# Gather indices copied eight tiles at once, one turn ahead, in two stages of a graph network

**Profiler page.** The page is one execution under the profiler, slowest core; times in us unless marked ns, Lnnn a source line. Parts: engine busy times, 40 slices in busy tenths (PEclk is TensorE's granted clock), DMA queues, the critical chain, the costliest instruction groups (busy, mean ns, idle before and its releaser), DMA issues. The chain is left out here.

```text
span 5705.7 us, 112355 instructions
## 1 busy us (share of the span) xinstructions
PE 4672.2 (82%) x30391; PEld 3600.7 (63%) x30417; DVE 4268.8 (75%) x8799; ACT 1589.9 (28%) x3428; POOL 3088.1 (54%) x3105
## 2 busy tenths in 40 slices
PE   1888888988898695999998999999999992477767
PEld 0344444444444594988888888888888882255632
DVE  4688888888888554878877878787877886677641
ACT  0211112222222242444444444444444440000000
POOL 2577777777777001777777777777777771000000
PEclk9899999999999696999999999999999996688869
DMA  1111111111112253433222222222222222344325
GB/s 37 55 17 29 29 39 40 51 50 51 55 58 39 80 202 79 76 71 71 74 73 71 71 74 74 71 71 71 76 71 71 74 74 59 103 119 113 108 97 199
DMA packets 305261, 420.05 MB, mean 74 GB/s; under 512 B 68429, under 2 KB 198669, under 8 KB 295486
## 3 DMA queue, kind: packets, MB, share of 16 engines
q1 hardware_dynamic: 225982, 311.56, 17.1%
q0 software_dynamic: 79232, 107.90, 10.2%
HBM read 311.35 MB, written 107.88 MB: 73 GB/s over the span
## 5 line engine op out<-in xcount | busy, mean ns | idle before, releaser
L1351 PE MATMUL ps<-area 128*128 128x512 bf16 (+5 forms) x9520 | 1915.5, 342 | 310.5 <-DVE area L978 95.9
L1351 PEld LDWEIGHTS ps<-area 128*128 128x128 bf16 (+1 forms) x9545 | 1000.4, 135 | 1056.2 <-DVE area L1278 169.3
L622 POOL DMA_INDIRECT area<-d_xw,area x880 | 1149.0, 1306 | 414.5 <-DVE r_area L985 207.3
L1355 PE MATMUL ps<-ident,area 128*128 128x128 f32 (+1 forms) x4681 | 694.9, 280 | 447.5 <-DVE area L1080 258.5
L654 POOL DMA_INDIRECT area<-d_q,area x784 | 860.6, 1098 | 337.9 <-POOL area L650 153.9
L1080 DVE TENSOR_TENSOR area<-area 128x640 f32<-128x640 f32 x784 | 642.1, 819 | 449.4 <-DMA area<-d_x,area 417.4
L977 DVE TENSOR_SCALAR area<-area,srcc_t 128x3125 bf16<-128x3125 f16 x880 | 918.2, 1043 | 76.4 <-PEq L1404 45.9
L1351 PE MATMUL ps<-c_a,xh 128*128 128x256 f32 x3920 | 974.6, 283 | 0.0
L736 ACT ACTIVATE xh<-ps 128x640 fp32r<-128x640 f32 x784 | 552.9, 705 | 1424.4 <-PE ps L1355 1343.5
L644 POOL DMA_INDIRECT area<-d_x,area x784 | 752.6, 960 | 339.4 <-issue 185.1
L1355 PEld LDWEIGHTS ps<-ident,area 128*128 128x128 f32 (+1 forms) x4681 | 545.9, 145 | 492.8 <-DVE area L1080 295.9
(11 more groups left out here) (290 smaller groups left out, 5428.1 us busy)
## 6 DMA issues: line engine op xcount, KB each, us to landing
area<-d_adj SPq DMA_DIRECT2D x50, 1562.5 KB, 6.5
area<-d_v SPq DMA_DIRECT2D x220, 256.0 KB, 2.7
d_v<-area SPq DMA_DIRECT2D x197, 256.0 KB
area<-in_edge_attr SPq DMA_DIRECT2D x392, 128.0 KB, 2.9
d_adj<-area SPq DMA_DIRECT2D x25, 1562.5 KB
area<-d_xw,area POOLq DMA_INDIRECT x880, 3.0
area<-d_x,area POOLq DMA_INDIRECT x784, 2.4
area<-d_q,area POOLq DMA_INDIRECT x784, 2.9
```

The source lines that it names most:

```text
L622: pool.indirect_dma_start(out=p3_msg[j * U + k], out_offset=None, in_=d_xw, in_offset=bass.IndirectOffsetOnAxis(ap=p3_idx[j][:, k:k + 1], ...
L1351: return nc.tensor.matmul(out, lhsT, rhs, start=start, stop=stop, **kw)
L1355: return nc.tensor.transpose(out, in_, ident[0:k, 0:k])
```

**Timings so far.**

- time, median of 3 runs: 5699.78 us (5693.59 to 5709.43)
- profiled execution: its time, its span: 5707.43 us, 5705.7 us
- busy: TensorE matmul (PE): 4672.2 us (82%)
- busy: VectorE (DVE): 4268.8 us (75%)
- busy: GpSimd (POOL): 3088.1 us (54%)
- busy: ScalarE (ACT): 1589.9 us (28%)
- 880 gathers from d_xw on GpSimd: 1149.0 us, mean 1306 ns
- 784 gathers from d_x on GpSimd: 752.6 us, mean 960 ns
- 784 gathers from d_q on GpSimd: 860.6 us, mean 1098 ns

**Reference program.**

```python
# layer 0: relational messages; the kernel also builds the adjacency matrix in this stage
XW = jnp.einsum('nf,rfo->rno', X, W)
msg = XW[etype, src] * A[:, None]
Y = jax.ops.segment_sum(msg, dst, num_segments=X.shape[0])
...
# layer 2: per edge, a tensor product of gathered features, and attention logits
q = (tfn_features @ Wq).reshape(n, H, DQK)
x_dst = tfn_features[edge_dst]
...
k = tensor_product(x_dst, edge_sh, wk, Cqk).reshape(-1, H, DQK)
v = tensor_product(x_dst, edge_sh, wv, Cv).reshape(-1, H, DV)
attn = jnp.einsum('ehd,ehd->eh', q[edge_src], k)
```

**Patch.** The index buffers hold eight columns instead of four. The copy for the next turn is issued ahead of the last gather of a turn, into the other of two buffers, and the wait for it stands ahead of the first gather of the next turn. In the adjacency stage the wait for four free message buffers at the head of each half turn is gone; the wait for one of them ahead of each gather stays. In the edge stage both loops are unrolled by two turns, and the last two turns stand behind the loop.

```diff
@@ -259,7 +259,7 @@
 
 
         c = Cut()
-        p3_idx = [c.take(U, dt=i32) for _ in range(2)]
+        p3_idx = [c.take(2 * U, dt=i32) for _ in range(2)]
         p3_msg = [c.take(D) for _ in range(2 * U)]
         p3_iota = c.take(N, dt=f16)
         p3_ohs = [c.take(N, dt=bf16) for _ in range(U)]
@@ -292,8 +292,8 @@
         p8_b1 = c.take(1)
         p8_w2 = c.take(2 * OK)
         p8_b2 = c.take(2 * OK, rows=64)
-        p8_xidx = [c.take(U, dt=i32) for _ in range(2)]
-        p8_qidx = [c.take(U, dt=i32) for _ in range(2)]
+        p8_xidx = [c.take(G, dt=i32) for _ in range(2)]
+        p8_qidx = [c.take(G, dt=i32) for _ in range(2)]
         p8_att = [c.take(U * P) for _ in range(2)]
         p8_sh = c.take(NT * S10)
         p8_xg = [c.take(D) for _ in range(G)]
@@ -609,19 +609,24 @@
                            allow_small_or_imprecise_dtypes=True)
             barrier(pool, 2)
 
-            with pool.Fori(0, NB // 2) as b2:
-                for j in range(2):
-                    pool.wait_ge(S("oh3"), b2 * (2 * U) + (j + 1) * U)
-                    hold(pool)
-                    nc.gpsimd.tensor_copy(p3_idx[j], xwi_t[:, ds(b2 * (2 * U) + j * U, U)]).then_inc(S("idx3"), 1)
-                    pool.wait_ge(S("idx3"), b2 * 2 + j + 1)
-                    hold(pool)
-                    for k in range(U):
-                        pool.wait_ge(S("oh3"), b2 * (2 * U) + (j * U + k + 1))
+            def slot_indices(buf, n):
+                nc.gpsimd.tensor_copy(p3_idx[buf], xwi_t[:, ds(n * 2 * U, 2 * U)]).then_inc(S("idx3"), 1)
+
+            nc.gpsimd.tensor_copy(p3_idx[0], xwi_t[:, 0:2 * U]).then_inc(S("idx3"), 1)
+            with pool.Fori(0, NB // 4) as b4:
+                for r in range(2):
+                    b2 = b4 * 2 + r
+                    for k in range(2 * U):
+                        pool.wait_ge(S("oh3"), b2 * (2 * U) + (k + 1))
                         hold(pool)
-                        pool.indirect_dma_start(out=p3_msg[j * U + k], out_offset=None, in_=d_xw,
-                                                in_offset=bass.IndirectOffsetOnAxis(ap=p3_idx[j][:, k:k + 1], axis=0)
-                                                ).then_inc(S(f"g_x{j * U + k}"), 16)
+                        if k == 2 * U - 1:
+                            slot_indices(1 - r, b2 + 1)
+                        if k == 0:
+                            pool.wait_ge(S("idx3"), b2 + 1)
+                            hold(pool)
+                        pool.indirect_dma_start(out=p3_msg[k], out_offset=None, in_=d_xw,
+                                                in_offset=bass.IndirectOffsetOnAxis(ap=p3_idx[r][:, k:k + 1], axis=0)
+                                                ).then_inc(S(f"g_x{k}"), 16)
             barrier(pool, 3)
 
             pool.wait_ge(S("sc_max"), 1)
@@ -632,29 +637,33 @@
             barrier(pool, 5)
             barrier(pool, 6)
 
-            with pool.Fori(0, NIT) as it:
+            def edge_gathers(it, r, last):
+                pool.wait_ge(S("idx8"), it * 2 + 2)
+                hold(pool)
                 for h in range(2):
-
                     pool.wait_ge(S("xs_made"), it * G + (h + 1) * U)
-                    hold(pool)
-                    nc.gpsimd.tensor_copy(p8_xidx[h], src_t[:, ds(it * G + h * U, U)]).then_inc(S("idx8"), 1)
-                    pool.wait_ge(S("idx8"), it * 4 + (h * 2 + 1))
                     hold(pool)
                     for j in range(h * U, (h + 1) * U):
                         pool.indirect_dma_start(out=p8_xg[j], out_offset=None, in_=d_x,
-                                                in_offset=bass.IndirectOffsetOnAxis(
-                                                    ap=p8_xidx[h][:, j % U:j % U + 1], axis=0)
+                                                in_offset=bass.IndirectOffsetOnAxis(ap=p8_xidx[r][:, j:j + 1], axis=0)
                                                 ).then_inc(S(f"g_x{j}"), 16)
                     pool.wait_ge(S("q_used"), it * G + (h + 1) * U)
                     hold(pool)
-                    nc.gpsimd.tensor_copy(p8_qidx[h], dst_t[:, ds(it * G + h * U, U)]).then_inc(S("idx8"), 1)
-                    pool.wait_ge(S("idx8"), it * 4 + (h * 2 + 2))
-                    hold(pool)
                     for j in range(h * U, (h + 1) * U):
+                        if j == G - 1 and not last:
+                            nc.gpsimd.tensor_copy(p8_xidx[1 - r], src_t[:, ds(it * G + G, G)]).then_inc(S("idx8"), 1)
+                            nc.gpsimd.tensor_copy(p8_qidx[1 - r], dst_t[:, ds(it * G + G, G)]).then_inc(S("idx8"), 1)
                         pool.indirect_dma_start(out=p8_qg[j], out_offset=None, in_=d_q,
-                                                in_offset=bass.IndirectOffsetOnAxis(
-                                                    ap=p8_qidx[h][:, j % U:j % U + 1], axis=0)
+                                                in_offset=bass.IndirectOffsetOnAxis(ap=p8_qidx[r][:, j:j + 1], axis=0)
                                                 ).then_inc(S(f"g_q{j}"), 16)
+
+            nc.gpsimd.tensor_copy(p8_xidx[0], src_t[:, 0:G]).then_inc(S("idx8"), 1)
+            nc.gpsimd.tensor_copy(p8_qidx[0], dst_t[:, 0:G]).then_inc(S("idx8"), 1)
+            with pool.Fori(0, NIT // 2 - 1) as i2:
+                for r in range(2):
+                    edge_gathers(i2 * 2 + r, r, False)
+            edge_gathers(NIT - 2, 0, False)
+            edge_gathers(NIT - 1, 1, True)
             for n in range(7, 11):
                 barrier(pool, n)
 
```

**Outcome.** Change in run time: -6.5%.

The changed kernel took 5336.15 us (median of four runs, 5313.35 to 5338.68) against 5698.67 us before, a ratio of 0.9353 with a 95% interval of 0.9324 to 0.9382. The profiled execution of the changed kernel is the shortest of its four (5313.35 us, span 5311.6 us); the other three took 5334.75 to 5338.68 us.

The account below looks back on a forecast made before the run. GpSimd was taken to bound both changed stages, with TensorE setting the end after the change. Savings of 80 us (adjacency, 880 tiles) and 180 us (edge, 784 tiles), together 260 us, gave 5440 us, range 5370 to 5540.

Parts of the forecast that it names:

- The main cause: Both changed stages: GpSimd bounds them; without copy waits and half the copies it needs 1370 us, not 1550, and 2035, not 2300.
- Waits in the adjacency stage: Adjacency window: 193.2 us ahead of first gathers, 0.95 for each of 204 copies, are the copy's completion, though the trace names VectorE.
- TensorE sets the end after the change: Both stages: once GpSimd is relieved, TensorE limits the gain, to 75 us in the adjacency and 165 us in the edge window.
- TensorE's recorded idle time as the upper bound of the gain: Edge window saves at most 206.3 us; adjacency window little more than 84.8 us, as 58.1 us behind evictions stay.
- the reserve: Edge window: only 165 of at most 206.3 us taken as gain, because GpSimd's new floor lies close to TensorE's.
- The copies' own time: GpSimd in the edge window: making half of the copies saves about 90 us.
- The way to the slower side: GpSimd shares something with a denser VectorE; edge gathers stretch to 1306 ns, adjacency gain is eaten: about 5830 us; slower 0.03.

**Why the prediction was right in its cause and too small in its size.**

**The main cause, forecast and shown.** GpSimd's own time for each turn bounded both stages, and in it the wait of a gather for the index copy made just ahead of it. The prediction took this from GpSimd's rows, which fill both windows, and from the engines that wait behind it. The first half of that argument is weak: GpSimd's rows fill the edge window of the changed kernel too (some 2106 us in 2100 us), where GpSimd is no longer the limit. The runs show it. Before the change a first gather stood 0.79 us behind its copy in the edge stage, four times for each eight tiles, and 0.95 us in the adjacency stage, twice for each eight. With these waits hidden but with as many edge copies as before, the edge stage took 2236.0 us, against 2484.7 before and 2221.2 with the whole change: 248.7 of 263.5 us come from hiding the wait, 14.8 from making half as many copies. With one wait of 0.94 us put back into each turn of eight tiles, and nothing else in that stage, the edge stage went up to 2283.6 us and VectorE waited for gathered x again.

**Waits in the adjacency stage: right.** The trace of before names VectorE as what ended the 0.95 us ahead of first gathers, and the prediction read them as the copy's completion. A copy of eight in the same turn, with one such wait for eight tiles, gave 1585.4 us, against 1668.2 before and 1544.3 with the copy ahead. Putting back the old wait for four free message buffers left TensorE's idle time where the change had brought it (85.1 and 87.4 us, 177.3 before), so the earlier start of the gathers is not the cause.

**TensorE sets the end after the change: right in the edge stage, in part in the other.** With no copies in the loops at all the edge stage took 2221.0 us, after 2221.2 us in the changed kernel, and TensorE was idle for 5.9 us in both. In the adjacency stage of the changed kernel TensorE goes from one tile to the next in its own 1.54 us (at most 1.57) in 565 of 877 steps; in 246 steps it takes more than that and up to 1.70 us, close to the 1.63 us at which VectorE makes its one-hots.

**The step that failed: TensorE's recorded idle time as the upper bound of the gain.** The prediction said that the edge window could save at most the 206.3 us that TensorE stands idle ahead of its transposes, and the adjacency window little more than the 84.8 us in which TensorE waits for VectorE. Scaled to whole stages these bounds are 223 us (206.3 x 784 / 725) and 91 us (84.8 x 880 / 817). The stages saved 263.5 and 123.9 us. The split is in the view by stretch: TensorE's idle time fell by 215.0 us in the edge stage (220.9 to 5.9) and by 89.9 us in the adjacency stage (177.3 to 87.4), about as much as the bounds allowed, and its *busy* time fell by 48.6 and 34.0 us as well, for the same matmuls. The busy time follows the stalls in the other runs too, for the same 18,424 matmuls of the edge stage at a granted clock of 1.00: 2261.7 us with that stage put back as it was, 2237.5 us with one wait for each turn, 2215.1 us with no copies. (The figure of the adjacency stage is less firm. It compares two traces with a granted clock of 0.98; three kernels that left TensorE as little idle time there, at 0.97, had 8 to 15 us more busy time.) A stall so costs more than the idle time that is recorded for it. The starts of the transposes show one. The kernel before:

```profile
3301.90 0.77 PE L1355 MATMUL ps<-ident,area 128*128 128x128 f32 x5 [1.46 <-DVE area L1080]
3304.65 0.71 PE L1355 MATMUL ps<-ident,area 128*128 128x128 f32 x5
3307.37 0.71 PE L1355 MATMUL ps<-ident,area 128*128 128x128 f32 x5
3310.07 0.71 PE L1355 MATMUL ps<-ident,area 128*128 128x128 f32 x5
...
3314.25 0.77 PE L1355 MATMUL ps<-ident,area 128*128 128x128 f32 x5 [0.86 <-DVE area L1080]
```

The changed kernel:

```profile
3301.04 0.71 PE L1364 MATMUL ps<-ident,area 128*128 128x128 f32 x5
3303.75 0.71 PE L1364 MATMUL ps<-ident,area 128*128 128x128 f32 x5
3306.45 0.71 PE L1364 MATMUL ps<-ident,area 128*128 128x128 f32 x5
3309.64 0.71 PE L1364 MATMUL ps<-ident,area 128*128 128x128 f32 x5
3312.33 0.71 PE L1364 MATMUL ps<-ident,area 128*128 128x128 f32 x5
```

Four tiles took 12.35 us with the stall and take 11.29 us without it, 1.06 us less, where 0.86 us of idle time are recorded. The kernel before shows the stall-free pitch of three tiles in four already, 2.70 to 2.75 us from one transpose to the next; the fourth, in which the hidden layer's matmuls lie too, coincides with the stall there, and only the changed kernel shows its 3.19 us. Two halves of 11.29 us make 22.6 us for a turn of eight tiles, 2213 us for 98 turns, and the stage came to 2221.2. The pitch, and not the idle time, is what gives the size.

Why the record is short shows best in the adjacency stage. Here are two tiles of the changed kernel, the first at VectorE's pitch of 1.63 us, the second at TensorE's own 1.54 us:

```profile
712.40 1.49 PE L1360 MATMUL ps<-area 128*128 128x512 bf16 x7
713.73 0.36 PE L1360 MATMUL ps<-r_area 128*128 128x256 f32 x1
714.03 1.49 PE L1360 MATMUL ps<-area 128*128 128x512 bf16 x7
...
1007.94 1.49 PE L1360 MATMUL ps<-area 128*128 128x512 bf16 x7
1009.28 0.36 PE L1360 MATMUL ps<-r_area 128*128 128x256 f32 x1
1009.48 1.49 PE L1360 MATMUL ps<-area 128*128 128x512 bf16 x7
```

The slower tile shows no idle time either. Its seven matmuls start 0.30 us after the single one ahead of them (714.03 after 713.73), those of the faster tile 0.20 us after it (1009.48 after 1009.28). The record of that single matmul lasts 0.36 us and covers both, so a wait of up to 0.16 us, as an estimate from these rows, counts as busy. The Trainium skill, "Perfetto Trace Analysis", Per-engine timelines, says that the end of a TensorE instruction in a profile is computed from its size rather than observed. The records that overlap, and the busy time that fell by 48.6 us for 18,424 unchanged matmuls, fit that, though no run here shows the true ends.

**A second, smaller miss: the reserve.** The prediction took 165 of the 206.3 us in the edge window, because GpSimd's new time for a turn would lie close to TensorE's. Nothing had to be held back: TensorE's idle time went down to 5.9 us. GpSimd has more slack than its rows say, as twice as many copies, hidden, cost only 14.8 us.

**The copies' own time: saved on GpSimd, worth little to the stage.** The prediction counted some 90 us of copies saved on GpSimd in the edge window. Before the change the copies there took 181.2 us for some 725 tiles, the 114.0 us of the one kind and 67.2 us of the other:

```profile
L640 POOL COPY area<-src_t 128x4 int32 x181 | 67.2, 371 | 1.0
```

In the changed kernel they took 49.9 + 16.7 = 66.6 us for 744 tiles, so on GpSimd the saving was somewhat over 90 us. But GpSimd's time stops counting where TensorE sets the pace: making half as many copies brought the stage 14.8 us.

**The sum.** 80 + 180 us were forecast, 123.9 + 263.5 us came in the profiled execution. That one is the shortest of four; by medians the gain is 362 us, still above the 330 us that the lower end of the range allowed. Of the 127 us that the sum lacks against the profiled stages, some 83 are the busy time that fell and some 45 the reserve.

**The way to the slower side: seen, but weak.** Gathers of x in the edge stage did become longer beside a denser VectorE, 1030 ns in the mean after 953 ns, and those of q 1117 after 1103; far from the 1306 ns that would have made the kernel slower.

**What to carry to other kernels.**

A short copy that feeds the next instruction of the same engine through a semaphore costs its wait, here 0.79 to 0.95 us, more than its 0.2 to 0.6 us of work; make it one item earlier, into another buffer, and the number of copies hardly matters once another engine sets the pace. A low busy share (54% of the span here) does not clear an engine. That its instructions and its own fixed gaps fill a stage doesn't convict it either: in the edge stage GpSimd's still did after the change, when taking out all copies changed nothing. What told before the change was the chain behind it, VectorE waiting for the gathered rows and TensorE for VectorE. For the gain, take the pitch of the next limiting engine in a stretch without stalls, as far as the trace has one for every kind of tile: its recorded idle time is too small a bound.

**What the runs showed of the hardware that was not expected.**

A gather is tied to VectorE's instructions, and its duration takes up slack that the trace then shows nowhere else. The changed kernel in the adjacency stage, VectorE and GpSimd in the order of time:

```profile
1516.06 1.32 POOL L627 DMA_INDIRECT area<-d_xw,area  x1 [0.30 <-issue]
1516.24 1.03 DVE L986 TENSOR_SCALAR area<-area,srcc_t 128x3125 bf16<-128x3125 f16 x1
...
1517.69 1.33 POOL L627 DMA_INDIRECT area<-d_xw,area  x1 [0.30 <-issue]
1517.87 1.03 DVE L986 TENSOR_SCALAR area<-area,srcc_t 128x3125 bf16<-128x3125 f16 x1
...
1532.27 0.94 POOL L627 DMA_INDIRECT area<-d_xw,area  x1 [0.31 <-issue]
...
1534.75 1.04 DVE L986 TENSOR_SCALAR area<-area,srcc_t 128x3125 bf16<-128x3125 f16 x1 [3.47 <-PE ps L1360]
```

A gather that starts just ahead of a one-hot of 1.03 us ends 0.11 to 0.12 us after it (1517.38 after 1517.27, 1519.02 after 1518.90), so that one gather goes with one one-hot, at VectorE's pitch of 1.63 us. While VectorE stands still (for 3.47 us ahead of the last line) a gather takes 0.94 us. A kernel with no copies inside the loops had gathers of 1121 ns in the mean there, against 1286 ns, and 511.8 us of idle time between them, against 328.1 us, in the same 1400 us. Its edge stage took as long as the changed kernel's, with the same 0.30 us between gathers, and the gathers of x grew from 1030 to 1079 ns: two engines that look exactly balanced, of which one only follows the other. The Trainium skill, "SBUF — State Buffer", A bandwidth-pool intuition that's wrong (but worth ruling out), describes a lock on a port shared by VectorE and GpSimd, under which a descriptor write is held until VectorE's end plus some 115 ns; the 0.11 to 0.12 us of these rows agree. No run takes the lock away, so that it is the cause is argued and not shown; whether it couples them in the edge stage too is open.
